# Mixing the FFN weight units over the attention groups in a fused decoder layer

### What is the reference?

```python
x = x + attn(layernorm(x))            # 32 heads in 8 kv groups, plain and latent keys, then w_o and w_lo
x = x + cross(layernorm(x), ctx, ctx) # linear attention over channels
x = x + ffn(layernorm(x))

def ffn(x):                           # hidden 512, inner 1376
    A, g = _quant_act(x2, ri_in, 128)
    Wg = _quant_w(w_gate, ri_in, 128)
    Wu = _quant_w(w_up, ri_in, 128)
    h = silu(A @ Wg.T * g) * (A @ Wu.T * g)
    Am, gm = _quant_act(h, ri_mid, 128)
    Wd = _quant_w(w_down, ri_mid, 128)
    return Am @ Wd.T * gm

def _quant_w(w, reorder_index, select_num):   # blocks of 16 in a row, 4 bits
    wr = w[:, reorder_index]
    ...
    s = max(max(abs(wb)) / 7, 1e-8)
    q = round(clip(wb / s, -8, 7)) * s
```

### What does the change do?

The order of the 68 uses is built anew; what each use computes is the same, and so is the number of uses at each place. Down units of the first chunk come after three row turns, with two row turns behind each; those of the second chunk have one behind each; the remaining row turns alternate with backs; the third chunk's down turns come in groups 5 and 6. A down unit's back stands four to seven uses behind its turn. Ring slots are filled in the order down 0 to 7, gate rows, down 8 to 10, up rows; the gathers of a matrix's rows may come no earlier than six uses behind its last turn. All units now use five slots of `unit`; the eleven places in `wd_room` are dropped, and with them the wait for all row stores ahead of the first down back.

```diff
-UNITS = [("rows", m, i) for m in range(2) for i in range(FT)] + [("down", c, o) for c in range(NC) for o in range(KT)]
 NU_ROWS = 2 * FT
+def order():
+    first, second = ([("rows", m, i) for i in range(FT)] for m in range(2))
+    turn = lambda c, o: ("turn", ("down", c, o))
+    back = lambda c, o: ("back", ("down", c, o))
+    rows = iter([("turn", u) for u in first + second])
+    uses = [next(rows) for _ in range(3)]
+    waiting = []
+    for c, each in ((0, 2), (1, 1)):
+        for o in range(KT):
+            uses.append(turn(c, o))
+            uses += [next(rows) for _ in range(each)]
+            uses += waiting
+            waiting = [back(c, o)]
+    rows, backs = list(rows), waiting + [("back", u) for u in first]
+    while rows:
+        uses += [rows.pop(0), backs.pop(0)]
+    for o in range(KT):
+        uses += [turn(2, o), backs.pop(0)] + ([back(2, o - 1)] if o else [])
+    return uses + backs + [back(2, KT - 1)] + [("back", u) for u in second]
...
-USES = [("turn", u) for u in range(NU_ROWS)]
-for _d in range(len(UNITS) - NU_ROWS):
-    USES.append(("turn", NU_ROWS + _d))
-    if _d:
-        USES.append(("down_back", NU_ROWS + _d - 1))
-USES.append(("down_back", len(UNITS) - 1))
-USES += [("rows_back", r) for r in range(NU_ROWS)]
+USES = [(kind, UNITS.index(u)) for kind, u in ORDERED]
...
-RING_ITEMS = [("down", i) for i in range(FT)] + [("rows", r) for r in range(NU_ROWS)]
+RING_ITEMS = ([("down", i) for i in range(8)] + [("rows", r) for r in range(FT)] + [("down", i) for i in range(8, FT)]
+              + [("rows", r) for r in range(FT, NU_ROWS)])
...
+def stored_by(q):
+    kind, i = RING_ITEMS[q]
+    return USES.index(("turn", last_row_unit(i // FT))) + 6 if kind == "rows" else 0
...
-        while left and len(at[v]) < 1 and free_after(left[0] - RING) <= v:
+        while left and len(at[v]) < 1 and max(free_after(left[0] - RING), stored_by(left[0])) <= v:
...
 def unit_of(mem, u):
-    place = unit_place(u)
-    return mem.wd_room[:, place * DM:(place + 1) * DM] if place < FT else mem.unit[:, place - FT, :]
+    return mem.unit[:, u % UNIT_SLOTS, :]
...
-                if q == FT:
-                    for place in range(STORES):
-                        pool.wait_ge(stored[place], stores_before(NU_ROWS, place))
+                if kind == "rows":
+                    for place in range(UNIT_SLOTS):
+                        pool.wait_ge(stored[place], stores_to(place, last_row_unit(r // FT)))
...
-                    if u == NU_ROWS:
-                        for place in range(FT):
-                            act.wait_ge(stored[place], stores_before(NU_ROWS, place))
                     act.wait_ge(s["back"], backs_before(v) + 1)
...
-                    place = unit_place(u)
-                    before = unit_before(u, place)
-                    if before >= NU_ROWS:
-                        dve.wait_ge(s["back"], before + 1 - NU_ROWS)
+                    before = u - UNIT_SLOTS
+                    if before >= 0 and UNITS[before][0] == "down":
+                        dve.wait_ge(s["back"], back_number(before))
                     elif before >= 0:
-                        dve.wait_ge(stored[place], stores_before(u, place))
+                        dve.wait_ge(stored[u % UNIT_SLOTS], stores_to(u % UNIT_SLOTS, before))
```

More of the change, by code:

```diff
@@ L127, in link @@
         self.wait()
-UNITS = [("rows", m, i) for m in range(2) for i in range(FT)] + [("down", c, o) for c in range(NC) for o in range(KT)]
 NU_ROWS = 2 * FT
+def order():
[17 more added lines that the diff above has]
+    return uses + backs + [back(2, KT - 1)] + [("back", u) for u in second]
+ORDERED = order()
+UNITS = [u for kind, u in ORDERED if kind == "turn"]
 DOWN_TILES = [range(4 * c, min(4 * c + 4, FT)) for c in range(NC)]
@@ L136, with row_unit, last_row_unit, down_unit @@
 UNIT_SLOTS = 5
-USES = [("turn", u) for u in range(NU_ROWS)]
-for _d in range(len(UNITS) - NU_ROWS):
-    USES.append(("turn", NU_ROWS + _d))
-    if _d:
-        USES.append(("down_back", NU_ROWS + _d - 1))
-USES.append(("down_back", len(UNITS) - 1))
-USES += [("rows_back", r) for r in range(NU_ROWS)]
+def row_unit(r):
+    return UNITS.index(("rows", r // FT, r % FT))
+def last_row_unit(m):
+    return row_unit(m * FT + FT - 1)
+def down_unit(c, o):
+    return UNITS.index(("down", c, o))
+USES = [(kind, UNITS.index(u)) for kind, u in ORDERED]
+assert [u for kind, u in USES if kind == "turn"] == list(range(len(UNITS)))
 PLACES = 8
@@ L164, in ring_freed @@
     if kind == "down":
-        return "turned", NU_ROWS + KT * (i // 4 + 1)
-    return "back", len(UNITS) - NU_ROWS + i + 1
+        return "turned", down_unit(i // 4, KT - 1) + 1
+    return "back", back_number(row_unit(i))
 def free_after(q):
     kind, i = RING_ITEMS[q]
-    return USES.index(("turn", NU_ROWS + KT * (i // 4 + 1) - 1) if kind == "down" else ("rows_back", i))
+    return USES.index(("turn", down_unit(i // 4, KT - 1)) if kind == "down" else ("back", row_unit(i)))
+def stored_by(q):
+    kind, i = RING_ITEMS[q]
+    return USES.index(("turn", last_row_unit(i // FT))) + 6 if kind == "rows" else 0
 def fills():
@@ L190, in backs_before, with back_number, stores_to @@
     return len([1 for k, _ in USES[:v] if k != "turn"])
+def back_number(u):
+    return backs_before(USES.index(("back", u))) + 1
 def rope_columns(r):
     return slice(GROUP * HD, (GROUP + 1) * HD) if r == 1 else slice(0, GROUP * HD)
[L199 to L217, removed]
+def stores_to(place, u):
+    return 16 * len([v for v in range(u + 1) if v % UNIT_SLOTS == place and UNITS[v][0] == "rows"])
 def unit_of(mem, u):
-    place = unit_place(u)
-    return mem.wd_room[:, place * DM:(place + 1) * DM] if place < FT else mem.unit[:, place - FT, :]
+    return mem.unit[:, u % UNIT_SLOTS, :]
 def x_half(h):
@@ L366 @@
     "p_rdy PT_full pT_rdy AV_full aT_rdy o_done zeroed "
-    "wg_ld0 wg_ld1 turned ratio raised rounded quant stored0 stored1 stored2 stored3 stored4 stored5 stored6 stored7 stored8 stored9 stored10 stored11 stored12 "
-    "stored13 stored14 stored15 back u_hi u_lo "
+    "wg_ld0 wg_ld1 turned ratio raised rounded quant stored0 stored1 stored2 stored3 stored4 "
+    "back u_hi u_lo "
     "ring_ld0 ring_ld1 ring_ld2 ring_ld3 ring_ld4 ring_ld5 ring_ld6 ring_ld7 "
@@ L380, in layer_pass @@
     wg_ld = [s["wg_ld0"], s["wg_ld1"]]
-    stored = [s[f"stored{i}"] for i in range(STORES)]
+    stored = [s[f"stored{i}"] for i in range(UNIT_SLOTS)]
     ring_ld = [s[f"ring_ld{i}"] for i in range(RING)]
@@ L526, in at_use @@
                 kind, u = USES[v]
-                if kind == "turn" and 1 <= u <= NU_ROWS:
-                    product(u - 1)
-                if kind == "turn" and u >= NU_ROWS:
+                if v and rows_turn(v - 1):
+                    product(USES[v - 1][1])
+                if kind == "turn" and UNITS[u][0] == "down":
                     product(u)
@@ L593, in store_rows @@
                 act.dma_start(D["scratch"][m][i * P:i * P + n, :], unit_of(M, u)[0:n, :])\
-                    .then_inc(stored[unit_place(u)], 16)
+                    .then_inc(stored[u % UNIT_SLOTS], 16)
             def use(v):
@@ L604, in use @@
                     nc.scalar.activation(unit, unit, ACT.Copy, bias=-ROUND).then_inc(s["rounded"], 1)
-                    if 1 <= u <= NU_ROWS:
-                        store_rows(u - 1)
-                else:
-                    if u == NU_ROWS:
-                        for place in range(FT):
-                            act.wait_ge(stored[place], stores_before(NU_ROWS, place))
+                else:
                     act.wait_ge(s["back"], backs_before(v) + 1)
@@ L614, in use @@
                     ins.then_inc(s["u_hi"], 1)
+                if v and rows_turn(v - 1):
+                    store_rows(USES[v - 1][1])
             def uses(g, place):
@@ L784, in use @@
                         dve.wait_ge(s["quant"], u - UNIT_SLOTS + 1)
-                    place = unit_place(u)
-                    before = unit_before(u, place)
-                    if before >= NU_ROWS:
-                        dve.wait_ge(s["back"], before + 1 - NU_ROWS)
+                    before = u - UNIT_SLOTS
+                    if before >= 0 and UNITS[before][0] == "down":
+                        dve.wait_ge(s["back"], back_number(before))
                     elif before >= 0:
-                        dve.wait_ge(stored[place], stores_before(u, place))
+                        dve.wait_ge(stored[u % UNIT_SLOTS], stores_to(u % UNIT_SLOTS, before))
                     own.link(V.tensor_reduce(rec, bank, AX.X, ALU.max, apply_absolute_value=True))
-                    if u < NU_ROWS:
+                    if UNITS[u][0] == "rows":
                         top = M.w_top[0:n, UNITS[u][1], :]
@@ L1103, in use @@
                     pe.wait_ge(s["u_lo"], backs_before(v - 2) + 1)
-                if kind == "turn" and u < NU_ROWS:
-                    _, m, i = UNITS[u]
```

(32 more changed lines are left out.)

### What does the profiler show before the change?

One profiled execution on the slowest core, in us unless ns is written; L12 is line 12 of the kernel. 1 busy time (PEld: TensorE's weight loads), 2 busy tenths in 40 slices (PEclk: granted clock), 3 DMA queues, 4 the chain that ended last, 5 costly groups with the idle time before them and its releaser, 6 DMA issues.

```text
span 375.7 us, 4206 instructions; the slowest of 8 cores (363.8 to 375.7 us)
## 1 busy us (share of the span) xinstructions
PE 325.4 (87%) x1441; PEld 192.3 (51%) x1445; DVE 229.6 (61%) x510; ACT 132.1 (35%) x292; POOL 125.9 (34%) x129
## 2 busy tenths in 40 slices
PE   2887977889999999899999999999699667979882
PEld 1533446456654755655665555655653245535341
DVE  1133367799699789457557555536355833475881
ACT  2324314452533463244153152232452882012110
POOL 2054272432344245055136125344300465020410
PEclk9989996858888888888888899999899997899998
DMA  8999999791289459419808918536700000000000
GB/s 186 332 314 335 337 350 317 241 294 51 85 228 320 174 188 315 161 39 317 277 4 276 306 63 282 207 120 194 247 1 28 0 3 0 2 0 0 1 2 33
DMA packets 13354, 62.29 MB, mean 166 GB/s; under 512 B 1840, under 2 KB 2368, under 8 KB 10256
## 3 DMA queue, kind: packets, MB, share of 16 engines
q1 hardware_dynamic: 6448, 42.22, 34.8%
q0 software_dynamic: 3776, 14.11, 12.0%
q10 hardware_dynamic: 3104, 5.64, 4.0%
HBM read 56.06 MB, written 5.90 MB: 165 GB/s over the span
## 4 chain that ended last, share of the span: by engine, by line
PE 50%; DVE 25%; issue 8%; DMA 5%; ACT 5%; POOL 4%; SPq 1%; ACTq 0%; DVEq 0%; POOLq 0%
PE PJ L1147 16%; PE O L1189 8%; PE TB L1298 3%; DMA scratch<-wd_room 3%; DMA early<-x_Wo 2%; PE UB L1130 2%; PE TB L1288 2%; PE S L1276 2%; DVE u_rec L791 2%; DVE rope L764 2%; POOL roped L495 2%; PE PJ L1171 2%; PE S L1351 2%; ACT ring L645 1%; PE UB L1109 1%
## 5 line engine op out<-in xcount | busy, mean ns | idle before, releaser
L1147 PE MATMUL PJ<-qkv_room,xT 128*128 128x512 f32 (+1 forms) x192 | 86.7, 602 | 2.1 <-ACT ring L645 2.1
L1189 PE MATMUL O<-wo,early 128*128 128x512 f32 x128 | 67.0, 654 | 0.0
L1147 PEld LDWEIGHTS PJ<-qkv_room,xT 128*128 128x128 f32 x192 | 39.9, 219 | 35.9 <-issue 30.5
L495 POOL TENSOR_TENSOR roped<-rope 128x512 f32<-128x512 f32 (+1 forms) x24 | 23.9, 996 | 47.2 <-DVE rope L764 46.9
L503 POOL TENSOR_TENSOR unit<-unit,u_scale 128x512 f32<-128x512 f32 (+1 forms) x17 | 18.4, 1079 | 52.7 <-ACT unit L604 52.7
L583 ACT ACTIVATE early<-TB 128x512 f32<-128x512 f32 x32 | 17.3, 593 | 50.1 <-PE TB L1288 46.8
L761 DVE TENSOR_TENSOR rope<-PJ,const 128x512 f32<-128x512 f32 (+1 forms) x24 | 13.4, 557 | 34.9 <-PE PJ L1147 12.2
L1189 PEld LDWEIGHTS O<-wo,early 128*128 128x128 f32 x128 | 24.3, 209 | 19.7 <-issue 19.6
L503 POOL TENSOR_TENSOR wd_room<-wd_room,u_scale 128x512 f32<-128x512 f32 (+1 forms) x17 | 18.5, 1089 | 29.9 <-ACT wd_room L604 29.9
L803 DVE TENSOR_TENSOR w_room<-UB,w_room 128x512 f16<-128x512 f32 (+1 forms) x22 | 14.7, 677 | 19.0 <-ACT w_room L583 18.7
L459 POOL DMA_INDIRECT ring<-scratch,bits x22 | 21.7, 986 | 12.8 <-PE UB L1130 9.5
(11 more groups left out here) (229 smaller groups left out, 580.9 us busy)
## 6 DMA issues: line engine op xcount, KB each, us to landing
qkv_room<-w_qkv SPq DMA_DIRECT2D x8, 2560.0 KB, 13.3
wo<-w_o SPq DMA_DIRECT2D x16, 1024.0 KB, 14.7
scratch<-wd_room ACTq DMA_DIRECT2D x15, 256.0 KB, 3.0
wlk<-w_lk SPq DMA_DIRECT2D x8, 256.0 KB, 15.2
scratch<-unit ACTq DMA_DIRECT2D x5, 256.0 KB, 10.0
scratch<-wd_room ACTq DMA_DIRECT2D x2, 192.0 KB, 8.4
ring<-scratch,bits POOLq DMA_INDIRECT x22, 6.2
const<-constants SPq DMA_DIRECT2D x1, 266.5 KB, 3.0
```

The lines of the kernel that those rows point to most:

```text
L495: nc.gpsimd.tensor_tensor(M.roped[:, lo:lo + w], M.rope1[:, src], M.rope2[:, src], ALU.add).then_inc(s["roped"], 1)
L1147: ins = T.matmul(out, lhs[:, k, :], rhs[:, k, :], start=(k == 0), stop=(k == KT - 1))
L1189: ins = T.matmul(M.O[:, :], M.aT[:, g % 2, kind * GROUP + h, :], M.wo[:, q % WO_SLOTS, h, :], start=(q + h == 0), stop=(q == 2 * KVH - 1 a ...
```

### How long did it take before?

| | |
|---|---|
| median of 3 runs | 376.94 us (376.68 to 377.62) |
| profiled execution | 377.76 us, span of its slowest core 375.7 us |
| spans of the 8 cores | 363.8 to 375.7 us |
| TensorE busy on that core | 325.4 us (87%) |
| VectorE busy | 229.6 us (61%) |
| ScalarE busy | 132.1 us (35%) |
| GpSimd busy | 125.9 us (34%) |
| mean granted TensorE clock, slowest core | 0.890 |

### What did the forecast say?

It took TensorE to be the limit through the eight attention groups: 376.9 - 2 + 4.5 + 1 + 0.5 = 380.9 us, less 1.4 us given back, so 379.5 us was predicted, range 375.5 to 383.0.

### Faster or slower?

The edit cost 3.1% of the run time.

The changed kernel took 392.76 us in the median of four executions (387.79 to 405.71) beside 377.28 us (376.68 to 379.25) for the kernel before; the undisturbed executions stand at a ratio of 1.0306, 95% interval 1.0215 to 1.0396. Some executions had one die at a lower clock than the other; the ratio leaves them out and the median does not. The profiled execution took 387.79 us, 10.0 us more than that of before (377.76 us), and the mean span of the eight cores rose from 371.1 to 381.7 us.

What follows compares the result with a forecast made beforehand.

Steps and rivals of the forecast that it cites:

- The stall: Group 5, place 3: TensorE stands about 4.5 us for the third of the last down gathers, its slot freed one use ahead.
- The lag of a product behind its turn: Group 5: GpSimd starts the product for the turn at place 2 4.4 us after that turn, then needs 1 us.
- The give-back of 1.4 us: Behind the stall the units, rope sums and keys are then ready, so 1.4 us is taken off the sum.
- VectorE's waits for a back: Twice or so VectorE waits for a back standing one use behind its own turn: an estimated 1 us on TensorE.
- The gain: Attention groups: 2 us won from TensorE's short waits for units, partly from dropping the first down back's hold for row stores.
- 3.1 us that TensorE waits for units: Waits behind a unit's ratio, 1.0 us, and behind a back transpose's subtraction, 2.1 us; all that the change could win.
- TensorE is the limit through the eight groups: Attention groups: TensorE is busy almost throughout in most stretches, and the change neither removes nor shortens its work.
- The first gathers: Kernel start: the first down unit wants four gathers already in group 0, which costs about 0.5 us more.

### Why was the prediction right in its direction and wrong in its size?

**Main cause.** The change gathers down rows 8 to 10 last, and the third of these gathers can start only when the use just ahead of the turn that reads it has freed its ring slot. TensorE stood 7.0 to 9.0 us for it on all eight cores in attention group 5 (of 0 to 7), which grew from 26.2 to 36.4 us while the kernel's mean span grew by 10.6 us. With those gathers issued ahead of five others, no gather was waited for there and group 5 took 29.1 us; with the turn moved two uses away, the wait for the gather shrank to 1.5 to 4.0 us on six cores and vanished on two (there TensorE stood 1.9 us for a subtraction of VectorE). On one chip, with the units in seven places in both builds, the early gather took the kernel from 386.81 to 381.35 us.

**Direction: right.** The forecast said slower, with this stall as the largest term, and named its parts: a slot freed one use ahead, a product that GpSimd owes first, and a gather on its way. It gave 379.5 us, with a range up to 383.0; the measured ratio of 1.0306 to 376.9 us is 388.5 us.

**The stall: the mis-sized term.** It was put at 4.5 us and measured 7.0 to 9.0, 7.7 in the mean. The lag of a product behind its turn was taken as 4.4 us from another place of the group; here it was 6.7 us (217.48 to 224.18 on core 1). In this place VectorE comes to the unit 3.2 us after the turn's start, behind a back and the rope, where it was 1.6 us in the place of the reading; and the unit is wider (512 columns in place of 352), which takes 0.8 us more on VectorE and ScalarE. The gather landed after 6.1 us on core 1 and 8.1 us on core 4, where 5.9 had been taken; on every core a w_o load had been issued 0.4 us ahead of it, while the gather before it, without one, landed after 3.9 us on core 1. That the load delays it is likely and was not tried. The Trainium skill, DMA: Bandwidth & Descriptors, Anatomy of one DMA, has a fit for a transfer issued by GpSimd: 2.0 us plus its bytes divided by 436e3; for 96 rows of 2 KB that is an estimate of 2.5 us. The 6.1 to 8.1 us measured here differ from it, and the measurement decides.

**The clock behind a standstill: missing.** The sum had no term for it. After the wait four output matmuls took 3.01 to 3.67 us on the eight cores, where they take 1.91 us at a granted clock of 1.00. That is 1.1 to 1.8 us more, and the turn itself took 0.35 us more. The granted clock of the 3.5 us after the standstill was 0.58, mostly the lower of TensorE's two levels, 1.2 of 2.4 GHz. With the gather issued early, the same four took 1.91 us on six cores, and 2.31 us on the two whose mean granted clock was 0.89 in that execution. The Trainium skill, TensorE: Matmul & The Clock Gate, Part 1, has the clock gated down to half rate when TensorE has been idle. The trace agrees, with 3.67 us on five cores against 1.91.

**The give-back of 1.4 us: right, and rather larger.** The forecast took 1.4 us off because units, rope sums and keys would be ready behind the stall. On one chip, with seven places in both builds, the standstill was 8.5 us and the slowed matmuls cost 1.8 us, 10.2 in sum, but the early gather shortened group 5 by only 8.0. The other 2.2 us are waits for the rope sum (1.8 us) and for a back's subtraction (0.4 us) that the early gather brings out and the standstill covers, on all eight cores.

**What the moved work costs in groups 5 and 6: put at nothing.** With the gather early, group 5 still took 28.8 us on the six cores with a mean granted clock over 0.93, where such cores of the kernel before took 25.8. Of these 3 us TensorE's own work is 0.9 us: the number of uses in a group was kept, as the forecast said, but they hold 30 matmuls in place of 26. The rest is waiting, 3.0 us in place of 1.0 on one core, for the rope sum, the softmax and a back. VectorE was busy 18.7 us of that group in place of 14.9. Group 6 kept 1.1 us more.

**The five unit slots: not seen.** The prediction priced VectorE's waits for a back, 1 us for about two of them; one came, 1.3 us of VectorE's time in group 1. It did not price the waits for a store once sixteen places become five. Both together cost group 1 2.1 us in the mean (31.8 us against 29.7 with seven places, where neither is there). The slots alone in the kernel before, with its order and ring kept, made it 2.25% slower (386.72 against 376.76 us; interval 1.4 to 3.1%).

**The gain: the size near by luck, the mechanism not.** It was put at 2 us, as part of 3.1 us that TensorE waits for units, on the ground that TensorE is the limit through the eight groups. These waits fell from 7.4 to 6.1 us in the mean of the cores (the forecast had left out 2.8 us of them, behind the subtraction of the row backs). What was gained came elsewhere: group 2 became 3.0 us shorter and group 3 0.6. VectorE had been busy 27.0 of 30.0 us in group 2 and TensorE had waited 2.5 us for the softmax on five cores, so VectorE was the limit there. The forecast read its rows from the slowest core, whose granted clock was 0.81 in that group and whose TensorE waited 0.2 us there.

**The first gathers: 0.5 us, hardly seen.** TensorE waited for them on one core of the changed kernel, 1.2 us, and on the other seven not at all.

**The account.** Groups 0 to 6 differ by -0.1, +1.2, -3.0, -0.6, +0.6, +10.2 and +1.1 us, in sum 9.4 (9.5 from the unrounded totals). Group 5 in means: 7.7 for the standstill, 1.9 for the clock behind it, 2.8 for the moved work (29.1 us with the early gather against 26.2), less 2.3 that the standstill covers. What stays open is part of the last 1.2% of the build with the gather early and seven places: its mean span is 2.3 us over that of before on the same chip, and its slowest core stands further above that mean.

### What carries over to other kernels?

When work is reordered around a ring, check for every load which use frees its slot and which use reads it, and price the path in between from that very place: what the issuing engine still owes, the landing time beside the loads that run there, and then the stall on the engine that waits. A room given up for "simpler" slots is a deadline on every store that leaves them; count uses until reuse against the slowest landing. Spreading load over stages gains only where the loaded engine was the limit, and its new home has to be read for the same thing. Which engine is the limit has to be read from several cores: the slowest core may be the one whose TensorE was given a lower clock, and its rows then hide the waits of the others.

### What did the hardware show that was not expected?

Two waits of TensorE close together, 1.74 us for the rope sum and 1.49 us for the gather (core 0 of the build with the turn two uses later), were followed by four output matmuls in 3.17 us in place of 1.91. On core 1 of the build with the gather moved ahead one wait of 1.76 us (199.73 us) was followed by four in 3.49 us, and a later one of 1.83 us by four in 1.91. So even a short standstill can cost more than its own length, but need not. An idle 512-column bf16 matmul shows a duration of 0.38 us in the profile but eighteen of them took 4.08 us: a filler has to be sized by its pitch, 0.23 us. VectorE stood 4.2 to 7.5 us at the first softmax of group 0 on four of eight cores, in the kernel before as in the changed one (2.8 to 7.5 us), and the profile names only a remote releaser for it. Group 0 took 30.0 to 32.8 us on these cores and 27.3 to 29.0 on the other four (changed: 30.5 to 33.2 and 27.8 to 28.5), so part of the spread between cores comes from there and not from the change.
